# A decoder kernel on eight cores: products on a cleared tile ahead of the first transposition, and a new order of steps on four engines

**Profile.** The page is one execution under the profiler, slowest core; times in us unless marked ns, Lnnn a source line. Parts: engine busy times, 40 slices in busy tenths (PEclk is TensorE's granted clock), DMA queues, the critical chain, the costliest instruction groups (busy, mean ns, idle before and its releaser), DMA issues.

```text
span 163.1 us, 4105 instructions; the slowest of 8 cores (161.3 to 163.1 us)
## 1 busy us (share of the span) xinstructions
PE 137.7 (84%) x1494; PEld 92.3 (57%) x1494; DVE 110.2 (68%) x344; ACT 73.5 (45%) x159; POOL 64.5 (40%) x175
## 2 busy tenths in 40 slices
PE   0199986479999999999988875999976788979999
PEld 0065544246666764878764652876743455647773
DVE  6879887379887488663767659878415694762742
ACT  3076245318467455376545142786631337302420
POOL 7643557301635718130252114953502019921311
PEclk9999999969999999999999999999999999999999
DMA  5989515400000010000001900000000000000000
GB/s 121 123 217 369 211 49 137 118 2 4 0 2 4 0 38 0 4 0 4 0 0 20 177 2 0 4 0 8 0 4 0 0 0 4 0 0 0 4 16 18
DMA packets 3940, 6.77 MB, mean 42 GB/s; under 512 B 1032, under 2 KB 2960, under 8 KB 3728
## 3 DMA queue, kind: packets, MB, share of 16 engines
q1 hardware_dynamic: 3488, 6.04, 13.6%
q10 hardware_dynamic: 432, 0.46, 2.1%
HBM read 5.59 MB, written 0.92 MB: 40 GB/s over the span
## 4 chain that ended last, share of the span: by engine, by line
PE 60%; DVE 17%; DMA 8%; ACT 6%; issue 5%; POOL 2%; SPq 1%; DVEq 0%; POOLq 0%; ACTq 0%
PE ps L601 8%; PE ps L577 7%; PE ps L640 6%; PE ps L549 6%; PE ps L516 6%; DMA k_store<-ctx_parts 5%; PE ps L569 4%; DVE mx L1057 4%; DMA K<-k_store 4%; PE ps L691 2%; PE ps L683 2%; PE ps L701 2%; PE ps L469 2%; PE ps L571 2%; DVE junk L1055 2%
## 5 line engine op out<-in xcount | busy, mean ns | idle before, releaser
L900 ACT ACTIVATE probs<-ps 128x512 f32<-128x512 f32 (+1 forms) x64 | 35.0, 570 | 14.5 <-PE ps L577 13.2
L516 PE MATMUL ps<-K,Q 128*128 128x512 bf16 (+2 forms) x80 | 23.5, 338 | 5.3 <-DMA K<-k_store 2.2
L1055 DVE CUSTOM_DVE_ANT_0 junk<-ps,maskq_add 128x512 bf16<-128x512 f32 x32 | 21.6, 689 | 5.5 <-PE ps L516 5.2
L577 PE MATMUL ps<-Q,K 128*128 128x128 bf16 x240 | 23.2, 219 | 0.6 <-ACT probs L900 0.4
L577 PEld LDWEIGHTS ps<-Q,K 128*128 128x128 bf16 x240 | 18.2, 98 | 8.3 <-ACT probs L900 1.0
L1057 DVE TENSOR_REDUCE mx<-ps 128x1 f32<-128x512 f32 (+2 forms) x32 | 18.5, 615 | 6.1 <-PE ps L516 6.1
L321 POOL TENSOR_TENSOR roots<-mv,power 128x1 f32<-128x1 f32 x14 | 7.9, 561 | 35.1 <-DVE mv L1000 35.0
L450 POOL TENSOR_TENSOR mx<-mx 128x4 f32<-128x4 f32 x20 | 4.0, 198 | 42.4 <-DVE mx L1057 27.3
L549 PE MATMUL ps<-idle 128*128 128x512 bf16 x69 | 18.0, 380 | 0.1
L601 PE MATMUL ps<-probs,V 128*32 128x128 f32 x480 | 16.0, 275 | 0.3 <-ACT probs L900 0.3
L851 ACT COPY hT<-ps 128x128 f32<-128x128 f32 x14 | 3.6, 266 | 25.6 <-PE ps L469 25.6
(11 more groups left out here) (207 smaller groups left out, 280.9 us busy)
## 6 DMA issues: line engine op xcount, KB each, us to landing
W<-weights_dram SPq DMA_DIRECT2D x2, 512.0 KB, 12.6
W<-weights_dram SPq DMA_DIRECT2D x1, 896.0 KB, 11.1
k_store<-ctx_parts SPq DMA_DIRECT2D x6, 128.0 KB
rows<-rows_dram SPq DMA_DIRECT2D x1, 516.5 KB, 13.7
K<-k_store SPq DMA_DIRECT2D x2, 192.0 KB
K<-k_store SPq DMA_DIRECT2D x3, 128.0 KB, 6.8
K<-k_store SPq DMA_DIRECT2D x1, 384.0 KB, 5.2
cT<-ctxT_dram ACTq DMA_DIRECT2D x1, 256.0 KB, 3.6
```

Source lines behind the costliest of these rows:

```text
L516: ins = mm(dst[:, i * keys:(i + 1) * keys], Q[p][:, a, tile_of(t)], K[p][:, b, 0:keys], start=p != 2, stop=True, skip_group_check=True)
L577: ins = mm(dst[:, at:at + P], K[p][:, b, tile_of(kt)], Q[p][:, a, tile_of(t)], start=p == 3 and kt == 0, stop=True, skip_group_check=True)
L900: A.activation(probs[:, n % PROBS, 0:width_of(n)], bank(EB[n % 2])[:, 0:width_of(n)], ACT.Exp, scale=SCALE[FOURS[q][0]]).then_inc(sem("pro ...
L1055: ins = V_.tensor_tensor_reduce(junk[:, n % 2, :], b, maskq_add[:, t, :], 1.0, NEG_EXP, ALU.add, ALU.max, to)
```

**Old kernel.**

| | before |
|---|---|
| time, median of 3 runs | 164.82 us (164.68 to 165.06) |
| profiled execution, slowest core (core 1), span | 163.1 us |
| spans of the 8 cores | 161.3 to 163.1 us |
| spans of the 5 cores whose mean granted clock was 1.000 | 161.3 to 162.4 us |
| PE (TensorE matmul) busy | 137.7 us, 84% |
| DVE (VectorE) busy | 110.2 us, 68% |
| ACT (ScalarE) busy | 73.5 us, 45% |
| POOL (GpSimd) busy | 64.5 us, 40% |
| idle products (L549) | 69, 18.0 us busy |
| chain that ended last, by engine | PE 60%, DVE 17%, DMA 8%, ACT 6%, issue 5% |

**Reference program.**

```python
x = x + L0_attn(layernorm(x))        # causal linear attention, 16 heads of 8, phi = elu + 1
x = x + L0_xattn(layernorm(x), ctx)  # softmax cross attention, 16 heads of 8, additive mask
x = x + L0_ffn(layernorm(x))         # 8 experts, the two best of softmax(x @ Wg + bg)
x = x + L1_attn(layernorm(x))        # causal softmax attention in a window of 128, 16 heads
x = x + L1_xattn(layernorm(x), ctx)  # softmax(s) - lam * softmax(s - 1), 8 heads of 16, then a relu ffn, two norms
x = x + L1_ffn(layernorm(x))         # rms norm and ternary weights, gelu, 128 -> 512 -> 128
```

**Modification.** GpSimd clears `idle` first, before it makes the identity. Idle products that stand ahead of the first step of TensorE's thread K wait for `idle` alone and write bank 2; the others are as before. The order strings of all four engines are new. TensorE's has 84 letters I instead of 69: four of them come before the first transposition, three between the third step of A and the first step of K. The other threads have as many real steps as before; letters above that number do nothing.

```diff
@@ ORDER
     "tensor":
-        "AAAKKAAKKAABAAAAABABABBBABAABAABXXXAXBXXBNXXEEBBBXEXEXNXVXEXBXEXENXEEXENXEXEVXEXENXEXEVVANXAEEAXEAEXXEEVAXAEXN"
-        "AAEXAEAAEXEVAENAEVEAAEEAXXAXVXXNBXKEBNEXBEVNEXVBENEBEEBVVABAABBBAAAIIAAAXXBXXBXXNBBXEEXBBXEXENXEEVXEXNEXEENXXE"
-        "NEVVENEAEEVVVABBIBIIIIABBIIIIBBBBXXAXXXXANXIXEEAENEEIEIIEIEVVIIBIIIIIBIIBIIIAIIIIXIINIIBIIBIIBAIIIIIIIIIIAABII"
-        "BIBBIIIIBIAIIIIIIEIIIVII",
+        "IIIIAAAIIIKKAAKKAABAAAAABABABBBIBAABIABAAXKXIAXIXBXBXNXBXEEBBXEXENXBEXXEEXVNXEXEXEXVNEXEXAEXEXENXEXVVXEXANEEAX"
+        "EAXEEXVXANEAAEXAXEAAAEEINVEAEAEVEAAKEAXXAXXVNIXXBEEXNBXNEBEIIENEIEEVBVVBVBABAIIABBBIIIAIIIIAIIBAIBAAAXIIXBXXBX"
+        "BXIINXBXIEEXXENEXXENEVEXEXNEEXENXEEVNEVEEVVVBABBAIAIBIBIBIBBIIAXXBXXIXIXNIXXEEAEENAEENINEEVVIIBBIBIAXVIIIIIXII"
+        "IBBBIAIIIIIAIIABABVEIBBEAIIAEIIIIIBIBIIXIKINIIVIIBIII",
+    "scalar":
+        "PPAAPAAAAKKAKKPKKAKAKBAAPBKKABABKEEEEEEEBBEEEEEEEEEAEEAEEEAEAEAEKEEEAEAAEEAAEEAPPABEBEEEEEEEBABABAABBBAABBBEEE"
+        "EBEEEEEEEEEEEEBKABABBBABEEAEEEEEEBBBEABAAEEBBAAKBBB",
     "vector":
-        "PPPPPPABPABPPPPPAAAPAPPKPAPKABAABPBABBAPAPPPBABXXBXXXXNBXXXXXNXXXXXNXXXXNXXNXXAXNXAXKAXXAAXNAXAAXANAAAXXAXXNBX"
-        "NXBXXNBNBBABAABBABXXXXBNBXXBXXXNXBXXNXXNXNKXNABBBABAKXXXXXXNXXANAABABBBBBABAXNABBB",
-    "scalar":
-        "AAPAPAAAKKAKKAKAKBKAKAKBKABKAPBEEBEEEEEEEEEBEEEEEAEAEEEAEEAEAEEEEAEKAAEEAAEAEABBEEEEBEEEEBPAABAAAABBBBBEBEEEEB"
-        "EEEEEEEAEEEEPBBABBBABAEEEEEEEEEBBBABABBAB",
+        "PPPPABAPBPPPPAAAAPKAPPPPPKAPPAAPBPBBABBAPPPABABXXBXXXXNBXXXXNXXXXNXXXXNXXXXXXNXKAXNXAXAXXANAAXXAAANKAAAXXXAXNK"
+        "XXBNXXNBNBBABBABABPBABXKXBXXXBXNXXXXNXNBXXNXXNXNPBABBABAXXXKXXXNXXAXNAABABBBBBNABABBABXXNABBAN",
     "gpsimd":
-        "PPPPPABPPPPPPPPKPPAPKKPBPAPPPPBPNNAPNPPNPNPPNPKANPBPANPANNNBKNPABNBPPPNNPANNNPBANNNAPBAPPAPBPBBBAB",
+        "PPPPPPABPPPPAPBPPPPKKPPKPPAPBPPANNPNBPPKPNNNPPANPNAPAPPNNNNBPABPNNNNKPNPBNPABKAPPNBNNAAPAPPPBBBKBAPBNAPBBNAP",
@@ GpSimd, prepare()
+                G.memset(idle[:].bitcast(F32), 0.0).then_inc(sem("prepared"), 1)
                 link(G.memset(ident[:], 0.0))
                 select(ident[:], ALU.not_equal, 1.0, [[-1, P]], 1).then_inc(sem("ident_ready"), 1)
                 done(G.memset(power[:, 0:1], -0.5))
                 link(G.memset(power[:, 1:3], 0.5))
                 yield
-                G.memset(idle[:], 0.0).then_inc(sem("prepared"), 1)
-                yield
                 yield from clear_values(0)
@@ TensorE, context()
+                in_front[0] = False
                 pe.wait_ge(sem("ident_ready"), 1)
@@ TensorE, idle_products()
-                    if c1_free[0]:
+                    if in_front[0]:
+                        mm(bank(EB[0]), idle[:, 0:P], idle[:], start=True, stop=True)
+                    elif c1_free[0]:
                         pe.wait_ge(sem("KV_ready"), 1)
@@
-            exp_units, c1_free = [0], [False]
+            exp_units, c1_free, in_front = [0], [False], [True]
```

**After the run.** The kernel now needs 0.63% more time.

| | before | changed |
|---|---|---|
| time, median of 8 runs each | 164.78 us (164.52 to 165.13) | 165.91 us (165.07 to 167.25) |
| ratio, 95% interval | | 1.0063 (1.0036 to 1.0089) |
| profiled execution, slowest core | 163.1 us | 164.3 us |
| PE busy | 137.7 us, 84% | 146.2 us, 89% |
| mean granted clock of the cores, profiled execution | 0.979 to 1.000 | 0.948 to 0.989 |

The changed kernel is 0.63% slower. This is the view by core of the changed kernel: span, then mean granted clock.

A forecast was written before the change was run, and what follows sets the result against it. TensorE, busy 84% of the span, was taken as the bound. Half of the head's 0.6 us, 0.7 us from the clock and 0.3 us from interleaving, less 0.5 us at the end, gave 0.8 us faster: 164.0 us, range 162.2 to 165.6.

The forecast's parts named there:

- Head, the norms earlier by 0.6 us: At the start, VectorE computes both norm statistics ahead of two K[3] presets; hn comes about 0.6 us earlier.
- Projections as slow as before in spite of four products at the front: First stage: about 4 us of idleness follow the four early products, so q0 still takes 1.19 us.
- Three products ahead of the context's projections cost its chain 0.65 us, which cancels its gain: First stage: three idle products between the first projections and the context's cost about 0.65 us, cancelling that chain's 0.6 us.
- Half of the head's gain reaches the end: Of the 0.6 us gained at the start, half shortens the whole kernel.
- The clock holds in the middle, 0.7 us won: Around 30 to 34 us, where the slowest core's clock was 0.52, four added idle products hold it up: 0.7 us won.
- End, three more products for 0.5 us: After the last sum, 19 idle products instead of 16, three more at 0.22 us: 0.5 us lost.
- Interleaving of the middle, 0.3 us, read from no row: Middle of the kernel: better interleaving of steps gains 0.3 us, a figure taken from no profile row.
- Way to the other side, 15 more idle products that are paid while the clock falls anyway, 166.2 us: 15 more idle products, 3.3 us, displace ready work; the clock falls anyway, half is paid: 166.2 us; slower overall given 0.28.

**Why the prediction was wrong.**

It forecast 164.0 us, 0.8 us faster; the change made the kernel 1.1 us slower (165.91 against 164.78 us, ratio 1.0063, 1.0036 to 1.0089).

**Main cause: the new order leaves TensorE thinly filled in three places, and at or a few microseconds behind them its granted clock falls to half.** The places are 17.7 to 19.3 us (with a shorter wait near 23 us), 118 to 124 us and 140 to 143 us. Before, in 18 runs, 83 of 144 core executions kept a mean clock of 1.000 and none was under 0.975; after, in 8 runs, 14 of 64 kept it and 38 were under 0.975. With 25 more products on the cleared tile in exactly these waits, and nothing else changed, every core ran at 1.000 and the kernel took 162.41 us, 3.5 us less than the changed kernel and 1.4% less than the one before. With only the 8 early ones it took 163.63 us and only late falls were left; with only the 17 late ones 163.57 us and only early falls were left. The time is that of the slowest of 8 cores, so a fall that hits one core in two is paid nearly every time. What isn't shown is why one core falls and another doesn't: without the 7 products at the front, 2 of 8 cores fell early in the profiled execution instead of 7, with the same wait in place.

The Trainium skill, "TensorE: Matmul & The Clock Gate", section "The HAM clock gate (the "warmup" mystery)", says that the default state is throttled and activity releases the throttle. The traces agree in the main: the granted clock of core 1 fell behind a thin stretch (0.71 of 2.00 us busy) and came back to 1.00 in a full one, and it stood at 1.00 throughout when fillers were added.

The same section of the Trainium skill, in its note on the peak-current limiter, says that dense matmuls on a third core of a die take the clock to 13/16, that is 0.81. The falls here went to 0.50, so that rule doesn't explain them.

Point by point:

- *Head, the norms earlier by 0.6 us: right, and too low.* On the slowest core the first transposition went from 7.26 to 6.64 us, the second from 9.28 to 7.43 us, and the first projection from 10.15 to 8.31 us; over all cores the projection came 1.4 us earlier on average.
- *Projections as slow as before in spite of four products at the front: right.* The q projection took 1.19 us in both; 3.60 us of idleness lay between.
- *Three products ahead of the context's projections cost its chain 0.65 us, which cancels its gain: cost about right, cancelling wrong.* They took 0.75 us on the slowest core (11.00 to 11.75 us), but more had been gained ahead of them: the context's first projection went from 12.85 to 11.75 us.
- *Half of the head's gain reaches the end: wrong.* The eight score products start at 19.29 us, before at 19.14 us. VectorE's memsets and casts, moved behind the norms, stand ahead of the copy of V that the scores wait for, which started at 18.46 us though its product had ended by 16.8 us. The prediction followed what left the head and didn't look up where it went.
- *The clock holds in the middle, 0.7 us won: wrong, and the failing step.* It looked at the stretch where the clock had fallen before (26 to 30 us) and counted fillers there. No fall began near that place now: from 32 us to beyond 110 us all 8 cores were at 1.00. It didn't ask where the new order opens thin stretches elsewhere. The letters told it: the old string has four idle products beside the output projections at 120 us, four more at 124 us and five between the transpositions of OT and An at 140 us; the new one has at most two together at the first places and none at the last. One fall from 20 to 31 us cost about 2.9 us on its core, by the first maximum product (35.27 against 32.41 us on the core without it), where 0.7 us had been counted as won.
- *End, three more products for 0.5 us: count right (19 against 16), size too high.* The idle products took 4.12 us of the chain instead of 3.48 us, but from the last sum to the end it is 4.40 against 4.17 us: 0.2 us.
- *Interleaving of the middle, 0.3 us, read from no row: right in sign, mis-sized by much.* From the first maximum product to the transposition of normalized rows near 121 us the one core that hadn't fallen by then took 88.6 us, against 91.2 to 91.6 us on the cores of the old kernel that kept 1.000: 2.6 us or more won. Over the whole kernel, cores that kept a clock of 1.000 took 160.19 us on average, before 161.27 us. With the fillers this 1.1 us grew to 1.6 us (159.68 us) and reached the time. The falls took back more than that.
- *Way to the other side, 15 more idle products that are paid while the clock falls anyway, 166.2 us: the outcome is near it, in part by luck.* That the clock falls was right. But the products are not what was paid for: with 25 more still, the kernel was 3.5 us faster. (Half of their 3.3 us on top of 164.8 us would be 166.5 us; the 166.2 us name no term for the rest.) Only the 7 at the front have a price of their own. Alone in the old order they made it 0.39% slower (165.19 us; 0.04% to 0.73%), and taken out of the new order they gave back 1.1 us (164.85 us). With the clock held by fillers their absence changed the mean span of a core by 0.4 us and the time by nothing that can be told (162.50 against 162.41 us). How the 1.1 us splits stays open. They have a part in the falls (59% of core executions under 0.975 with them, 39% without; in the old order 9% with them and none without). And at a clock of 1.000 a core took 1.0 us more with them in the new order, 0.55 us in the old one and 0.4 us with the fillers.

**What to carry to other kernels.**

When an order of steps changes, list the waits of TensorE that the new order opens, and judge its clock by them; a better order can lose all its gain and more there, above all when the slowest of many cores sets the time. Products on a cleared tile cost little inside a real wait and should be placed wait by wait; ahead of real work they can cost time, 0.5 us for 7 of them here. Work moved out of one wait is read again at the place to which it moves: here the first projection started 1.8 us sooner, and VectorE's preparation took 1.6 us of it back at the copy of V.

**What the hardware showed that was not expected.**

- The same program differs from core to core and run to run: in the changed kernel's runs the mean granted clock of a core was anywhere from 0.948 to 1.000, and its span from 159.6 to 165.5 us.
- The busy share of a stretch doesn't decide alone. Core 4 of the kernel before was busy 0.49 of 2.00 us from 122 to 124 us, with four idle products ahead and four behind, and kept 1.00; the changed kernel fell there after 1.04 and 1.30 of 2.00 us. Early in the program, two cores of the changed kernel without its front products were busy 0.53 of 2.00 us from 18 to 20 us and kept 1.00 for the next 98 us and more. What decides stays open.
- The granted clock reads 1.00 in the head although the products are slow: the q projection of 256 columns took 1.19 us there, and a context projection of 512 columns 1.02 us a little later. The durations have to be read beside the clock.
